# Feed-forward in blocks of 128 rows, with every step in a fixed slot behind its attention

## The chip, the cores and the metric

The kernel runs on one core of a Trainium2 chip. The metric is the device time of one execution in microseconds (us). Three executions of the kernel before took 2684.85 to 2687.27 us, with a median of 2685.37. A core has engines that run their own instruction streams in order and wait for each other by semaphores: PE (TensorE, matrix products and transposes), DVE (VectorE), ACT (ScalarE, with its function tables), POOL (GpSimd), and SP, which here issues the DMA transfers. A table line of the trace names the line of the kernel's text as L1234.

## The reference

The input `x` has 4 batches of 256 rows of 256 columns. The block has three parts, each with a residual. All values are float32.

```python
x = x + cross_attention(layernorm(x), ctx_1024)     # 16 heads of 64, 4096 keys, top 32 kept
x = x + self_attention(layernorm(x))
x = x + ffn(layernorm(x))
```

The first part takes most of the time and is not touched. The two that follow, cut to what matters:

```python
# self attention: 16 heads of 16, with its own layernorm at the end
x = x + pos_encoding
Q, K, V = x @ Wq.T + bq, x @ Wk.T + bk, x @ Wv.T + bv
attn = softmax(Q @ K.T / scale * scale_matrix)
out = (attn @ V) * out_scale @ Wo.T + bo
x = layernorm(x + out, eps_rby) * gamma_rby + ln_beta

# feed-forward, with fp4_quant_dequant in blocks of 16 columns on rows and weights (I = 704)
gate = fp4_linear(x, w_gate); y = fp4_linear(x, w_up)
h = silu(gate) * y
return fp4_linear(h, w_down)
```

`fp4_quant_dequant` divides each block of 16 values by its largest absolute value over 6, rounds to a grid of eight magnitudes and multiplies back. The attention's layernorm sees its own input `x + out`; behind it the residual is added and the layernorm of the feed-forward follows at once.

## The kernel before, in words

`cross_attention` (not shown) leaves the updated rows in `x_sb`. Then `self_attention_and_ffn` runs the rest in slots t = 0 to 47. An attention unit is 128 rows of queries with four of the 16 heads; a batch has 8 units (two halves of 128 rows with four units each), the four batches 32. Slot t holds the logits of unit t, the maximum (`largest`), the exponentials, and, one slot later, the turning of the probabilities (`turn_probs`) and the product with V (`values`); two slots later `take_values` copies the result. Logits stand in one PSUM tile, so the logits of unit t+1 wait for the exponentials of unit t.

Beside this, each slot holds a few further steps. The function `beside(t)` is a table of eight rows, one for each place u in the batch of eight slots, and PE runs through it. The loops of DVE (L1158 to L1203) and ACT (L1269 to L1306) have the same steps by hand. All further steps share two PSUM tiles: `wide` (1024 columns: Q, K, gate, up, turn_h) and `narrow` (512 columns: turn_q, V, heads, turn_o, project, turn_x, weight, down). `USE` counts the uses of each tile in the order of `beside`; a use waits until the one ahead of it has been taken (`wide_free`, `narrow_free`).

The further steps, and the functions of the engines that take them:

- for the next batch: turn_q (transposes of the rows), Q (`take_q`, DVE), K (`take_k`, ACT), V (`take_v`, DVE), `make_xq` (DVE).
- heads: transposes of the attention's result of one half; `take_heads` (DVE) divides by the sums.
- turn_o, project: the product with Wo; then `attended` (DVE, adds the residual and takes mean and variance), `deviation` (ACT, the square root), `with_residual` (DVE, normalises, adds, mean and variance again), `deviation`, `quantise_x` (DVE). All of these take a batch of 256 rows at once.
- turn_x, gate (`half_tanh` on ACT, `gated` on DVE), up (`multiplied` on DVE, which also computes the scales), `quantise_h` (DVE, rounding), turn_h (`take_h`, ACT), down (`finished`, DVE, and a store). These take one half of 128 rows.
- weight: in slots 0 to 8 DVE quantises the weights of the feed-forward in nine pieces (`quantise_weights`), PE turns them a slot later.

A batch's attention ends at slot 8b + 7; its project comes in slot 8b + 11, its first gate in 8b + 15, its last down in 8b + 23. So the last 16 slots have no attention.

`scaled` and `rounded` are chains of small DVE instructions. Each waits for the one ahead through `link`. A function of ACT needs its table: exponential and tanh are served by one table here, the square root by another, and the loads (`ACT_TABLE_LOAD`) appear in ACT's stream where the functions change; copies need none of their own.

Of the kernel before, what the change touches and what calls it, by code (L numbers as in the profile page):

```python
# [768 lines left out]
SLOTS = ALL_UNITS + 2 * UNITS  # L769
# [11 lines left out]

def beside(t):

    if t < 0:
        return [("narrow", "turn_q", 0, 0), ("wide", "Q", 0, 0), ("wide", "K", 0, 0), ("narrow", "V", 0, 0)]
    b, u = divmod(t, UNITS)
    uses = ([("wide", "up", b - 2, 0), ("narrow", "turn_q", b + 1, 0)],
            [("wide", "gate", b - 2, 1), ("narrow", "heads", b - 1, 1)],
            [("narrow", "V", b + 1, 0), ("wide", "up", b - 2, 1), ("narrow", "turn_o", b - 1, 0)],
            [("narrow", "project", b - 1, 0), ("wide", "turn_h", b - 2, 0)],  # L790
            [("wide", "Q", b + 1, 0), ("narrow", "down", b - 2, 0)],
            [("narrow", "heads", b, 0), ("wide", "K", b + 1, 0)],
            [("wide", "turn_h", b - 2, 1), ("narrow", "turn_x", b - 1, 0)],
            [("wide", "gate", b - 1, 0), ("narrow", "down", b - 2, 1)])[u]
    uses = [use for use in uses if 0 <= use[2] < B]
    if 1 <= t <= WEIGHT_PIECES:
        uses.append(("narrow", "weight", 0, t - 1))
    return uses


USE = {}
for _t in range(-1, SLOTS):
    for _use in beside(_t):
        USE[_use] = sum(use[0] == _use[0] for use in USE)


def self_attention_and_ffn(nc, ctx, x_sb, ident, out, sa_wq, sa_wk, sa_wv, sa_wo, sa_cols, sa_rows, rby, freqs, positions,
# [35 lines left out]
    qa = sb("qa", [P, I])  # L843
    qn = sb("qn", [P, I])
    scale = sb("scale", [P, I // BLK])
    inv_scale = sb("inv_scale", [P, I // BLK])
# [4 lines left out]
    stats2 = sb("stats2", [P, TT, 6])  # L851
    mv2 = sb("mv2", [P, TT, 2])
    std2 = sb("std2", [P, TT])
    rstd2 = sb("rstd2", [P, TT])
# [4 lines left out]
    turned_o = sb("turned_o", [P, 2, T])  # L859
    turned_x = sb("turned_x", [P, 2, T])  # L860
# [9 lines left out]
    o_sb = sb("o_sb", [P, TT, DM])  # L870
    y_sb = sb("y_sb", [P, 2, TT, DM])
    xf = sb("xf", [P, TT, DM])
    xfq = sb("xfq", [P, TT, DM])
    tanh_sb = sb("tanh_sb", [P, TT, I])
    h_sb = sb("h_sb", [P, TT, I])
    hq_sb = sb("hq_sb", [P, TT, I])
    hT_sb = sb("hT_sb", [P, TT, IT * P])
    x_out = sb("x_out", [P, TT, DM])

    logits = psum("logits", [P, HG * T])  # L880
# [649 lines left out]
```

## Time and profile before

| what | value |
|---|---|
| median of three executions | 2685.37 us (2684.85 to 2687.27) |
| the profiled execution | 2682.08 us, its span 2680.3 us |
| mean granted PE clock | 0.969 of the full 2.4 GHz |
| PE, DVE, ACT busy over the span | 2541.4, 2055.0, 2085.3 us |
| start of the stage that is changed | 2327.7 us from the start of the span |
| first logits of slot 0 | 2368.4 us |
| end of attention (turn_probs of the last unit) | 2599.4 us |
| end of the span | 2680.3 us |

The first 87% of the span are the cross attention, where PE is nearly always busy. The page's strip of 40 slices shows the stage that is changed in its last five: PE falls from 9 tenths to 6 to 8, and its granted clock from 9 tenths to 6 to 9:

```profile
PE   6999999999999999999999999999999999667875
PEclk9999999999999999999999999999999999876987
```

A mean over the span says nothing here on what the change is worth. The views that do are windows that cut the stage at its slots, and the timeline within it. A granted clock of 1.00 is 2.4 GHz and of 0.50 is 1.2 GHz; a window between them has stretches of both. An idle time in brackets names what ended it: `[5.80 <-DVE h_sb L1131]` is 5.80 us of waiting that the DVE instruction of L1131 ended.

### The profile page before, as it was taken

What the parts mean: (1) busy time and instruction counts of PE and PEld (TensorE: products, weight loads), DVE (VectorE), ACT (ScalarE), POOL (GpSimd) and SP (SyncE); (2) the same over time, 40 slices, a digit from 0 to 9 for tenths busy, and PEclk for the clock granted to TensorE, in tenths of its full rate; (3) what the DMA queues carried; (4) which work ended last, traced back from release to release, by engine and by line L of the source; (5) the groups of instructions that cost most, each with busy time, mean ns of one, the idle gap of its engine ahead of it and who ended that gap; (6) DMA issues with size and microseconds to landing.
All of it is one profiled execution on the core that took longest, in us unless ns stands there. A gap on an engine that the chain in (4) does not pass through costs nothing. (4 is left out here: it accounts for less than half of the span.)

```text
span 2680.3 us, 69504 instructions
## 1 busy us (share of the span) xinstructions
PE 2541.4 (95%) x26068; PEld 1818.4 (68%) x26068; DVE 2055.0 (77%) x7710; ACT 2085.3 (78%) x3166; POOL 127.8 (5%) x276
## 2 busy tenths in 40 slices
PE   6999999999999999999999999999999999667875
PEld 3677777777777777777777777777777777555653
DVE  4877777778787778877777777787877787667675
ACT  4888888888888888888888888888888887536651
POOL 0000000000000000000000000000000000100000
PEclk9999999999999999999999999999999999876987
DMA  2000000020000000110000000200000000100000
GB/s 91 8 10 9 8 9 9 9 67 7 9 7 8 9 9 8 40 40 9 8 9 8 9 9 9 67 7 9 7 9 9 8 8 6 70 1 1 5 5 8
DMA packets 43887, 42.47 MB, mean 16 GB/s; under 512 B 24032, under 2 KB 38528, under 8 KB 43648
## 3 DMA queue, kind: packets, MB, share of 16 engines
q1 hardware_dynamic: 43648, 40.18, 4.8%
q14 instruction: 198, 1.62, 0.2%
q8 instruction: 41, 0.67, 0.1%
HBM read 39.12 MB, written 1.05 MB: 15 GB/s over the span
## 5 line engine op out<-in xcount | busy, mean ns | idle before, releaser
L360 DVE MAX8 cand<-scores 128x8 f32<-128x128 f32 x4096 | 825.2, 276 | 242.2 <-issue 242.0
L404 DVE SCALAR_TENSOR_TENSOR probs<-scores,top,probs 128x1024 f32<-128x1024 f32 x512 | 646.5, 1291 | 154.4 <-POOLq L307 154.4
L500 ACT ACTIVATE probs<-scores,neg_max 128x1024 f32<-128x1024 f32 x512 | 590.0, 1163 | 1.8 <-DVE neg_max L380 1.8
L476 ACT ACTIVATE scores<-ring 128x1024 f32<-128x1024 f32 x512 | 503.9, 1024 | 15.6 <-PE ring L635 7.2
L635 PE MATMUL ring<-keys,q_x 64*128 64x512 f32 x2048 | 510.0, 617 | 5.5 <-issue 5.5
L658 PE MATMUL o_acc<-pt,values 128*64 128x128 f32 x8192 | 505.5, 276 | 0.0
L476 ACT ACTIVATE pt<-ring 128x1024 f32<-128x1024 f32 x512 | 499.4, 1041 | 5.8 <-PE ring L650 5.8
L604 PE MATMUL ring<-wv_x,ctx_sb 128*128 128x128 f32 x4096 | 492.8, 279 | 0.1
L604 PEld LDWEIGHTS ring<-wv_x,ctx_sb 128*128 128x128 f32 x4096 | 468.6, 192 | 27.4 <-issue 26.4
L596 PE MATMUL ring<-ctx_sb,wk_x 128*128 128x512 f32 x1024 | 467.9, 600 | 0.0
L658 PEld LDWEIGHTS o_acc<-pt,values 128*64 128x64 f32 x8192 | 444.0, 137 | 17.3
L650 PEld LDWEIGHTS ring<-ident,probs 64*128 64x128 f32 x8192 | 316.5, 139 | 141.6 <-issue 141.3
L635 PEld LDWEIGHTS ring<-keys,q_x 64*128 64x128 f32 x2048 | 176.9, 186 | 242.5 <-issue 233.5
L650 PE MATMUL ring<-ident,probs 64*128 64x64 f32 x8192 | 318.5, 225 | 8.9 <-issue 7.3
L596 PEld LDWEIGHTS ring<-ctx_sb,wk_x 128*128 128x128 f32 x1024 | 185.0, 191 | 202.1 <-issue 199.8
L476 ACT ACTIVATE values<-ring 128x1024 f32<-128x1024 f32 x128 | 131.2, 1025 | 169.1 <-PE ring L604 169.1
L476 ACT ACTIVATE keys<-ring 128x1024 f32<-128x1024 f32 x128 | 131.1, 1024 | 156.5 <-PE ring L596 156.5
L368 DVE MAX8 top<-cand_left 128x8 f32<-128x256 f32 x384 | 142.9, 414 | 0.0
L303 POOL TENSOR_TENSOR flag_twice<-flag_sum 1x1 f32<-1x1 f32 x64 | 11.7, 183 | 2142.2 <-ACT y_heads L518 2058.2
L500 ACT ACTIVATION_READ_ACCUMULATOR probs<-scores,neg_max 128x1 f32 x512 | 110.1, 215 | 0.0
L371 DVE MATCH_REPLACE8 cand_left<-top,cand_left 128x256 f32<-128x256 f32 x256 | 102.8, 409 | 0.0
L1263 ACT ACTIVATE e_sb<-logits,neg_top 128x256 f32<-128x256 f32 x128 | 58.8, 473 | 32.5 <-DVE neg_top L1068 32.5
(177 smaller groups left out, 1497.7 us busy)
## 6 DMA issues: line engine op xcount, KB each, us to landing
ctx_sb<-ctx_t SPq DMA_DIRECT2D x16, 1024.0 KB, 5.2
wq_x<-w_pack SPq DMA_DIRECT2D x32, 128.0 KB, 2.3
wk_x<-w_pack SPq DMA_DIRECT2D x32, 128.0 KB, 2.3
wv_x<-w_pack SPq DMA_DIRECT2D x32, 128.0 KB, 2.1
wo_x<-w_out SPq DMA_DIRECT2D x32, 128.0 KB, 2.0
x_sb<-x SPq DMA_DIRECT2D x1, 1024.0 KB, 5.4
out<-x_out SPq DMA_DIRECT2D x8, 128.0 KB, 1.7
gate_in<-w_gate SPq DMA_DIRECT2D x1, 768.0 KB, 6.2
```

The lines of the kernel that those rows point to most:

```text
L360: last = dve.max(cand[:, h, head, 8 * k:8 * k + 8], scores[:, h, head, k * GRP:(k + 1) * GRP])
L368: return dve.max(top[:, par, head, 8 * r:8 * r + 8], src)
L371: return dve.match_replace(cand_left[:, head, :], top[:, par, head, 8 * r - 8:8 * r], cand[:, par, head, :] if r == 1 else cand_left[:, he ...
L404: dve.scalar_tensor_tensor(out=probs[:, head, chunk], in0=scores[:, par, head, chunk], scalar=top[:, par, head, TOPK - 1:TOPK], in1=probs[ ...
L476: return act.activation(dst, src, ACT.Copy)
L500: act.activation(probs[:, head, chunk], scores[:, par, head, chunk], ACT.Exp, bias=neg_max[:, par, head:head + 1], scale=float(D) ** -0.5, ...
L596: last = pe.matmul(ring[slot][:, u * 512:(u + 1) * 512], wk_sb[:, c, :], ctx_sb[:, c, key:key + 512], start=(c == 0), stop=(c == 1))
L604: last = pe.matmul(ring[slot][:, i * P:(i + 1) * P], ctx_sb[:, c, key:key + P], wv_sb[:, c, :], start=(c == 0), stop=(c == 1))
L635: ins = pe.matmul(dst, q_sb[rows, h, :], keys[rows, c * CH:(c + 1) * CH], start=True, stop=not with_mask)
L650: ins = pe.transpose(ring[slot][:, half * CH + dst:half * CH + dst + D], probs[rows, head, key:key + P], ident[rows, rows])
L658: ins = pe.matmul(o_acc[par][cols, 0:P], values[:, c * (CH // P) + k, cols], pt[:, c % 4, head * CH + k * P:head * CH + (k + 1) * P], star ...
L1263: ins = act.activation(e_sb[:, t % 2, h, :], logits[:, h * T:(h + 1) * T], ACT.Exp, bias=neg_top[:, t % 2, h:h + 1], accum_out=sums[:, b % ...
```

## The change

The unit of everything behind the attention becomes a block k of 128 rows (k = 0 to 7). Every step of block k has a fixed slot behind its first attention unit at 4k: heads 4k+5, turn_o +6, project +8, norm +9, quantise_x +10, turn_x +11, gate +13, up +15, round +16, turn_h +20, down +22. The steps ahead for the next batch have fixed places too: turn_q in slot 0 of a batch, Q and the rows in 2, V in 3, K in 6. The order inside a slot is given by `PE_ORDER` for PE and by the order of the `if` lines for DVE and ACT; `values`, which was the last step of PE's slot, is now in that order and stands ahead of turn_x and weight. Slots now run from 0 to 50.

Tiles that held both halves hold one (o_sb, xf, xfq, tanh_sb, h_sb, hT_sb, turned_o, turned_x); hq_sb and mv2 keep two places, y_sb all eight. The scratch of `scaled` and `rounded` is now one for the rows (`rows_room`) and one for the hidden columns (`hidden_room`), so that a quantise_x can stand between the scaling and the rounding of another block. The scaling of a block is its own function (`scale_hidden`, in the slot of up), apart from `multiplied`. take_q moves behind `quantise_weights` in its slot.

Cut to the core:

```diff
-    uses = ([("wide", "up", b - 2, 0), ("narrow", "turn_q", b + 1, 0)],
-            [("wide", "gate", b - 2, 1), ("narrow", "heads", b - 1, 1)],
...
+STEP = {"heads": 5, "turn_o": 6, "project": 8, "norm": 9, "quantise_x": 10, "turn_x": 11, "gate": 13, "up": 15, "round": 16,
+        "turn_h": 20, "down": 22}
+
+AHEAD = {"turn_q": 0, "Q": 2, "V": 3, "K": 6, "rows": 2}
+SLOTS = (BLOCKS - 1) * HALF_UNITS + STEP["down"] + 1
+WIDE = ("gate", "up", "turn_h", "Q", "K")
+
+PE_ORDER = ("down", "V", "project", "K", "turn_q", "turn_o", "turn_h", "heads", "up", "gate", "Q", "values", "turn_x", "weight")
+
+def due(step, t):
+    k, rest = divmod(t - STEP[step], HALF_UNITS)
+    return k if rest == 0 and 0 <= k < BLOCKS else None
+
+def ahead(what, t):
+    b, rest = divmod(t - AHEAD[what], UNITS)
+    return b + 1 if rest == 0 and 1 <= b + 1 < B else None
```

```diff
-        def deviations(b):
-            y = y_sb[:, b % 2]
-            for half in range(TT):
-                ins = dve.bn_stats(stats2[:, half, :], y[:, half, :])
-            link(ins)
-            for half in range(TT):
-                ins = dve.bn_aggr(mv2[:, half, :], stats2[:, half, :])
-            ins.then_inc(var_ready, 1)
+        def deviations(k, i):
+            link(dve.bn_stats(stats2[:], y_sb[:, k, :]))
+            dve.bn_aggr(mv2[:, i, :], stats2[:]).then_inc(var_ready[i], 1)
...
-        def quantise_x(b):
-            normalise(xf, b, 1)
-            scaled(link, blocked(xf[:]), TT * DM // BLK)
-            link(rounded(link, blocked(xfq[:]), TT * DM // BLK))
+        def quantise_x(k):
+            normalise(xf[:, 0, :], k, 1)
+            scaled(link, rows_room, blocked(xf[:]))
+            rounded(link, rows_room, blocked(xfq[:]))
             dve.sem_inc(xfq_ready, 1)
```

The loop of DVE and of ACT after the change:

```diff
+            if due("project", t) is not None:
+                attended(due("project", t))
+            if due("down", t) is not None:
+                finished(due("down", t))
+            if due("round", t) is not None:
+                round_hidden(due("round", t))
+            if ahead("V", t) is not None:
+                take_v(ahead("V", t))
+            if due("up", t) is not None:
+                multiplied(due("up", t))
+            if due("heads", t) is not None:
+                take_heads(due("heads", t))
+            if due("quantise_x", t) is not None:
+                quantise_x(due("quantise_x", t))
+            if ahead("rows", t) is not None and ahead("rows", t) + 1 < B:
+                make_xq(ahead("rows", t) + 1)
+            if due("up", t) is not None:
+                scale_hidden(due("up", t))
+            if due("norm", t) is not None:
+                with_residual(due("norm", t))
+            if due("gate", t) is not None:
+                gated(due("gate", t))
             if t < WEIGHT_PIECES:
                 quantise_weights(t)
+            if ahead("Q", t) is not None:
+                take_q(ahead("Q", t))
...
+            if due("turn_o", t) is not None:
+                take_block(turned_o, "turn_o", due("turn_o", t))
+            if ahead("turn_q", t) is not None:
+                take_q_rows(ahead("turn_q", t))
+            if due("turn_h", t) is not None:
+                take_h(due("turn_h", t))
+            if due("turn_x", t) is not None:
+                take_block(turned_x, "turn_x", due("turn_x", t))
+            if due("gate", t) is not None:
+                half_tanh(due("gate", t))
+            if due("project", t) is not None:
+                deviation(due("project", t), 0)
             if 1 <= t <= WEIGHT_PIECES:
                 take_weight(t - 1)
+            if due("norm", t) is not None:
+                deviation(due("norm", t), 1)
+            if ahead("K", t) is not None:
+                take_k(ahead("K", t))
```

What this moves is seen in each engine's order of instructions. First ACT in slots 24 to 26. Before (avT_sb is take_values, eT_sb the copy of the turned probabilities, e_sb the four exponentials):

```order
L1208 ACTIVATE avT_sb<-avT_ps 128x128
L1208 ACTIVATE eT_sb<-eT_ps 128x2x8x64
L1263 ACTIVATE e_sb,sums<-logits,neg_top 128x256 x4
L1208 ACTIVATE avT_sb<-avT_ps 128x128
L1208 ACTIVATE eT_sb<-eT_ps 128x2x8x64
L1263 ACTIVATE e_sb,sums<-logits,neg_top 128x256 x4
L1242 ACTIVATE tanh_sb<-wide 128x704
L1208 ACTIVATE avT_sb<-avT_ps 128x128
L1208 ACTIVATE eT_sb<-eT_ps 128x2x8x64
L1263 ACTIVATE e_sb,sums<-logits,neg_top 128x256 x4
L1208 ACTIVATE turned_o<-narrow 128x512
```

And after, from behind the exponentials of slot 24 (std is the square root):

```order
L1239 ACT_TABLE_LOAD
L1239 ACTIVATE std<-mv,eps 128x1
L1205 ACTIVATE avT_sb<-avT_ps 128x128
L1205 ACTIVATE eT_sb<-eT_ps 128x2x8x64
L1264 ACT_TABLE_LOAD
L1264 ACTIVATE e_sb,sums<-logits,neg_top 128x256 x4
L1243 ACTIVATE tanh_sb<-wide 128x704
L1239 ACT_TABLE_LOAD
L1239 ACTIVATE std<-mv,eps 128x1
L1205 ACTIVATE avT_sb<-avT_ps 128x128
L1205 ACTIVATE eT_sb<-eT_ps 128x2x8x64
L1264 ACT_TABLE_LOAD
```

Three slots that held no root hold two roots and four table loads; before, both roots of a batch stood in slots 27 and 28. In the whole stage the loads go from 15 to 31, and of these 13 and 25 stand ahead of the last exponentials.

Next, PE behind the last unit of attention. Before, from its last `values` (the 32x128 product) on:

```order
L1449 MATMUL avT_ps<-eT_sb,v_sb 32x128 x8
L1337 MATMUL wide<-gateT,turned_x 128x512 x2
L1337 MATMUL wide<-gateT,turned_x 128x192 x2
L1395 MATMUL narrow<-ident,avT_sb 128x128 x4
L1337 MATMUL wide<-upT,turned_x 128x512 x2
L1337 MATMUL wide<-upT,turned_x 128x192 x2
L1317 MATMUL narrow<-ident,o_sb 128x128 x4
L1330 MATMUL narrow<-wo_sb,turned_o 128x256 x4
L1357 MATMUL wide<-ident,hq_sb 128x128 x5
L1357 MATMUL wide<-ident,hq_sb 64x128
L1363 MATMUL narrow<-downT,hT_sb 128x256 x6
```

After, from the same point:

```order
L1443 MATMUL avT_ps<-eT_sb,v_sb 32x128 x8
L1388 MATMUL narrow<-ident,avT_sb 128x128 x4
L1326 MATMUL wide<-gateT,turned_x 128x512 x2
L1326 MATMUL wide<-gateT,turned_x 128x192 x2
L1352 MATMUL narrow<-downT,hT_sb 128x256 x6
L1306 MATMUL narrow<-ident,o_sb 128x128 x2
L1326 MATMUL wide<-upT,turned_x 128x512 x2
L1326 MATMUL wide<-upT,turned_x 128x192 x2
L1306 MATMUL narrow<-ident,xfq 128x128 x2
L1319 MATMUL narrow<-wo_sb,turned_o 128x256 x2
L1346 MATMUL wide<-ident,hq_sb 128x128 x5
L1346 MATMUL wide<-ident,hq_sb 64x128
```

The last heads step stands ahead of the gate and no longer behind it, a down stands between gate and up, and turn_o, turn_x and project take two instructions (one block) where they took four.

## Rows read from the trace of the kernel before

**Rows 1.** Busy time by window, slots 0-7, 8-15, 16-23, 24-31 and after slot 31.
```profile
2368.40:2428.64 60.24, 42.26 (x366) 29.85 (x365) 53.01 (x99) 30.21 (x90) 1.26 (x1) 0.73 0.00 1
2428.64:2485.89 57.25, 48.61 (x405) 33.53 (x405) 33.37 (x67) 35.73 (x97) 1.26 (x1) 0.72 0.00 1
2485.89:2544.35 58.46, 51.70 (x461) 36.84 (x457) 42.52 (x75) 37.07 (x100) 1.26 (x1) 0.94 0.01 4
2544.35:2599.37 55.02, 45.31 (x416) 30.28 (x412) 38.96 (x69) 34.50 (x94) 0.00 (x0) 0.88 0.02 6
2599.37:2680.30 80.93, 47.27 (x184) 29.61 (x180) 44.77 (x82) 11.52 (x20) 0.00 (x0) 0.80 0.02 8
```

**Rows 2.** Timeline of PE in slots 19 and 20: start, duration, line, operation, idle before.
```profile
2507.27 1.99 PE L1330 MATMUL narrow<-wo_sb,turned_o 128*128 128x256 f32 x8
2509.10 0.82 PE L1357 MATMUL wide<-ident,hq_sb 128*128 128x128 f32 x6
2509.85 0.66 PE L1449 MATMUL avT_ps<-eT_sb,v_sb 128*32 128x128 f32 x16
2511.63 1.13 PE L1421 MATMUL logits<-k_sb,q_sb 32*128 32x256 f32 x8 [1.12 <-ACT e_sb L1263]
...
2513.34 3.72 PE L1323 MATMUL wide<-turned_q,wq_sb 128*128 128x256 f32 x16
2516.89 2.95 PE L1363 MATMUL narrow<-downT,hT_sb 128*128 128x256 f32 x12
```

**Rows 3.** Timeline of ACT in slots 11 to 13, the table loads.
```profile
2458.11 1.28 ACT L1238 ACT_TABLE_LOAD   x1
...
2461.01 1.28 ACT L1263 ACT_TABLE_LOAD   x1
...
2464.25 1.28 ACT L1238 ACT_TABLE_LOAD   x1
```

**Rows 4.** DVE instructions by line and form from slot 0: count, busy, mean ns, idle.
```profile
L1068 DVE TENSOR_REDUCE neg_top<-logits 128x4 f32<-128x1024 f32 x32 | 39.1, 1223 | 22.9 <-PE logits L1421 20.6 <-DVE gate_in L982 0.3
...
L982 DVE TENSOR_TENSOR hq_sb<-qn,scale 128x704 f32<-128x704 f32 x8 | 7.1, 891 | 0.3
...
L982 DVE TENSOR_TENSOR down_in<-qn,scale 128x384 f32<-128x384 f32 x1 | 0.6, 558 | 0.0
```

**Rows 5.** Timeline of DVE in the tail, one stretch without a gap.
```profile
2617.76 0.89 DVE L1137 SCALAR_TENSOR_TENSOR h_sb<-h_sb,wide 128x704 f32<-128x704 f32 x1 [5.23 <-PE wide L1337]
...
2621.43 0.69 DVE L1108 TENSOR_TENSOR y_sb<-narrow,xq_bias 128x512 f32<-128x512 f32 x1
...
2623.22 0.49 DVE L977 TENSOR_SCALAR qa<-qn 128x704 uint32<-128x704 uint32 x1
...
2627.19 0.17 DVE L1099 RECIPROCAL rstd<-std 128x2 f32<-128x2 f32 x1
...
2630.57 0.39 DVE L1150 TENSOR_TENSOR x_out<-narrow,y_sb 128x256 f32<-128x256 f32 x1
2631.10 0.17 DVE L1099 RECIPROCAL rstd<-std 128x2 f32<-128x2 f32 x1
...
2636.72 0.69 DVE L982 TENSOR_TENSOR xfq<-qn,scale 128x512 f32<-128x512 f32 x1
```

**Rows 6.** Timeline of PE in the tail: the feed matmuls and the last down projection.
```profile
2600.02 2.63 PE L1337 MATMUL wide<-upT,turned_x 128*128 128x512 f32 x8
...
2612.58 5.06 PE L1337 MATMUL wide<-upT,turned_x 128*128 128x512 f32 x8 [5.80 <-DVE h_sb L1131]
...
2639.48 5.03 PE L1337 MATMUL wide<-gateT,turned_x 128*128 128x512 f32 x8 [0.78 <-ACT turned_x L1208]
...
2673.07 4.49 PE L1363 MATMUL narrow<-downT,hT_sb 128*128 128x256 f32 x12 [1.04 <-ACT hT_sb L1208]
```

**Rows 7.** Timeline, one wait of DVE (slot 4) and one of PE (slot 8).
```profile
2402.43 1.90 DVE L1048 TENSOR_SCALAR q_sb<-wide,cols,logit_scale 128x256 f32<-128x256 f32 x4 [3.05 <-PE wide L1323]
...
2435.74 1.11 PE L1350 MATMUL narrow<-ident,down_in 128*128 128x128 f32 x4 [2.93 <-ACT turned_q L1208]
```

More of the change, by code:

```diff
@@ L776, in head_of @@
     return (v // 2 * 2 + h % 2) * (P // FPAD) + v % 2 * 2 + h // 2
+HALF_UNITS = UNITS // TT
+BLOCKS = B * TT
+STEP = {"heads": 5, "turn_o": 6, "project": 8, "norm": 9, "quantise_x": 10, "turn_x": 11, "gate": 13, "up": 15, "round": 16,
[10 more added lines that the diff above has]
+    return b + 1 if rest == 0 and 1 <= b + 1 < B else None
 def beside(t):
     if t < 0:
-        return [("narrow", "turn_q", 0, 0), ("wide", "Q", 0, 0), ("wide", "K", 0, 0), ("narrow", "V", 0, 0)]
-    b, u = divmod(t, UNITS)
-    uses = ([("wide", "up", b - 2, 0), ("narrow", "turn_q", b + 1, 0)],
-            [("wide", "gate", b - 2, 1), ("narrow", "heads", b - 1, 1)],
[L789 to L797, printed above, removed]
+        return [("turn_q", 0), ("Q", 0), ("K", 0), ("V", 0)]
+    uses = []
+    for what in PE_ORDER:
+        if what == "values":
+            at = t - 1 if 1 <= t <= ALL_UNITS else None
+        elif what == "weight":
+            at = t - 1 if 1 <= t <= WEIGHT_PIECES else None
+        else:
+            at = ahead(what, t) if what in AHEAD else due(what, t)
+        if at is not None:
+            uses.append((what, at))
     return uses
@@ L905, in self_attention_and_ffn @@
     MUL, ADD = ALU.mult, ALU.add
-    def there(b):
-        return 0 <= b < B
     def weight_piece(k):
@@ L1096, in normalise @@
[L1096 to L1105 removed]
+            dve.wait_ge(narrow_free, USE["heads", k] + 1)
+            dve.sem_inc(o_ready, 1)
@@ L1313, in turn @@
         def turn(src):
+            parts = src.shape[1]
             for c in range(2):
-                for half in range(TT):
-                    at = c * T + half * P
+                for half in range(parts):
+                    at = (c * parts + half) * P
                     ins = pe.transpose(narrow[:, at:at + P], src[:, half, c * P:(c + 1) * P], ident[:])
@@ L1327, in project_rows @@
         def project_rows(src, w):
-            for half in range(TT):
+            for half in range(src.shape[2] // P):
                 for c in range(2):
@@ L1453, in _ @@
         pe.wait_ge(consts_in, 16 * 9)
-        for use in beside(-1):
-            further(use)
+        for what, k in beside(-1):
+            further(what, k)
         for t in range(SLOTS):
@@ L1460, in _ @@
                 turn_probs(t - 1)
-            for use in beside(t):
-                further(use)
-            if 0 <= t - 1 < ALL_UNITS:
-                values(t - 1)
+            for what, k in beside(t):
+                further(what, k)
 def kernel(**inputs):
```

335 lines of the change are left out of this document (134 added, 201 removed).

## The prediction, written before the change was run

> **What bounds the kernel now.** The first 2,327 us, the cross attention, are the same text in both kernels, so I read only the stage behind. I cut it by windows, one of eight slots each, and one for what is left after the last slot of attention [rows 1]. Their lengths are 60.2, 57.3, 58.5, 55.0 and 80.9 us, 311.9 in all, behind 41 us of preparation that does not change. In the first window DVE is busy 53.0 of 60.2 us: it quantises the weights and sets the pace. In the next three PE leads (48.6, 51.7, 45.3 us). In the tail no engine does: PE 47.3 and DVE 44.8 of 80.9 us. That is a chain, handed from engine to engine, and it is where most can be won.
>
> Then the timelines, for the price of a step. On PE, start to start: logits and the turning of the probabilities 1.71, project (256 rows) 1.83, turn_h 0.75, Q 3.55, down 2.88 [rows 2]; values 0.66, of which 0.06 lies beside the next; a feed (gate or up of 128 rows) 2.63, of which 0.1 lies beside the next, at the full clock. At the low clock the same feed takes 5.0 [rows 6]. A slot holds 2.3 us of attention on PE beside its other steps. But it can't be shorter than about 4.9 us, since logits, maximum (1.22 [rows 4]), exponentials (about 1.95) and the next logits form a ring. Where ScalarE leaves the exponential's table for a square root, that ring grows: from load to load in slots 11 to 13 are 6.14 us [rows 3], without any other work of ScalarE in between than two copies and the exponentials.
>
> **The change, part by part.**
>
> *Smaller pieces on DVE.* Steps on 256 rows (attended, with_residual, quantise_x) are split into two of 128. A tensor operation of 704 columns takes 0.89 us, of 384 0.56 us [rows 4]: 1.04 ns a column and 0.16 us fixed, so 256 columns 0.43 against 0.69 us for 512. Of the gapless stretch in the tail [rows 5], the attended part took 1.79, with_residual 3.38, quantise_x 6.31 us. Their halves come to about 1.18, 2.2 and 4.35 us, so a batch pays 0.6 + 1.0 + 2.4 = 4.0 us more on DVE. Where DVE has slack (42.5 busy of 58.5 us) this costs nothing; where it doesn't, it is in the slot sums below. From the same stretch: multiply and scale 3.67, round 3.97 us.
>
> *More table loads.* The deviation is taken per block, so the stage's loads go from 15 to 31, those before the last exponentials from 13 to 25; a pair costs 2 x 1.28 = 2.6 us and the root itself, six further pairs over 15 us of ScalarE. They fall in the first and second slot of each block. There ScalarE does: the load, the root, two copies 1.3, the load, exponentials 1.95, and then take_h (0.85) or tanh (0.76): about 7.0 us a slot. PE's own work in the second slot is 2.3 + heads 0.5 + gate 2.5 = 5.3, so that slot loses 1.7; the third, with down and Q or K on PE (9 us), covers its load. The Trainium skill, "ScalarE: Activation LUTs", section "What ACT_TABLE_LOAD costs", gives 1.28 us for the load and a drain of about 1.38 us with it. By it such a ring would be near 9 us. The rows hold two loads in their 6.14 us, and the root, the copies and the exponentials fill the rest: no room for the drains.
>
> *Slots of a block, from these rows.* With the order of the new code I follow when the three engines start each slot. First (project, turn_h; round on DVE): multiply and scale of the slot before end 2.2 us into it, then 1.25 for the maximum, 1.95 for the exponentials: the next logits at 5.5 us, 6.3 where DVE is 3 us late. Attended and round follow and keep DVE until 3 us into the next slot. Second (heads, gate): ScalarE has made its root 2.4 us into it, its copies 3.7, the load 5.0, the exponentials 7.0. Third (down, turn_o): the same with tanh and the second root, 6.95; with Q or K PE decides, 9.1 (2.3 + 2.9 + 3.6 + 0.3). Fourth (up, turn_x): PE 5.1, but behind quantise_x (4.35) the maximum starts 2.7 us late: 6.05; with V 6.7 (2.3 + 1.8 + 2.5).
> Slots 24 to 31: 2 x (5.5 + 7.0 + 6.95 + 6.05) = 51.0 at the full clock, plus 2 for stretches at the low clock (0.88 was granted before): 53.0 against 55.0.
> Slots 16 to 23, with down and turn_h of only one block: 5.9 + 6.5 + 6.85 + 6.7 + 6.35 + 7.0 + 9.1 + 5.6 = 54.0, plus 2: 56.0 against 58.5.
> Slots 8 to 15: the new order puts up(0) here (2.5 us), and still DVE has only 33.4 + 4 us of work. Slots 8 to 10 stay at the low clock as before: 8.8, 7.5, 8.3; then 5.1, 4.9, 6.3, 6.95, 5.4: 53.5 against 57.3. What goes is the feed at half clock and the wait at the end (8.3 us in slot 15 before).
> Slots 0 to 7: DVE's work is unchanged, but take_q now stands behind the weights and not ahead of them, so its wait of 3.05 us for Q [rows 7] goes. 57.7 against 60.2.
>
> *The tail.* Before, gates 5 to 7, four ups, four roundings and four downs are left, and the whole 256-row part of the last batch (project to quantise_x) stands in line ahead of its first gate. After, gates and ups 5 to 7 are left, one up fewer and one down more, and each block's parts interleave. DVE: 44.8 busy, less multiply and scale 3.6, plus the halves' 4.0 and one finish 0.45, plus 2.2 left over from slot 31: 47.8, with the small gaps between instructions about 50. Walking DVE's order from the start of slot 32 at the full clock, numbers being the block and the end of each step: scale(4) 2.2, attended(6) 3.4, round(4) 7.2, heads(7) 8.3, with_residual(6) 10.5, gated(5) 11.4 (its tanh is there at 9.5), finished(3) 12.2 (down(3) ended at 11.7), quantise_x(6) 16.6, multiply and scale(5) 20.2, attended(7) 21.4, round(5) 25.3, with_residual(7) and gated(6) 28.4, finished(4) 28.9, quantise_x(7) 33.2, multiply and scale(6) 36.8, round(6) 40.7, gated(7) 41.6, finished(5) 42.1, a wait for up(7) until 44.4, multiply and scale(7) 48.0, round(7) 51.9. Up to there PE and ScalarE are late only for down(3) and up(7), since each gate is behind a turn_h that waits for the multiply of the block ahead, not for its rounding. Then finish(6), turn_h 0.8, take_h 0.9, down 3.0, finish 0.4 and the store 2.3: 59.5. The low clock: gate(7), up(7) and the last down follow thin stretches of PE, as the rows at 5.06, 5.03 and 4.49 us did [rows 6]; of 2.5 + 2.5 + 1.5, some hidden, I take 6. The tail is 65.5 against 80.9.
>
> *Sum.* 57.7 + 53.5 + 56.0 + 53.0 + 65.5 = 285.7 against 311.9: 26 us less. The profiled execution has a span of 2680.3 and a time of 2682.08 us, 1.8 around it; the median of the three runs, 2685.37, is 3.3 above that. I carry the difference over: 2685.4 - 26.2 = 2659.
>
> The unpriced items, from both sides: the low clock after the change is worth from 0 (all stretches full) to some 20 us more (all six feeds of the tail at 5.0 instead of 2.5 and four in slots 8 to 31 as well, some under cover); I take 10, as before it was 8 to 10. The halves' fixed cost could be hidden (-4) or wholly on the path (+4 a batch).
>
> **Rivals.**
> *A, the low clock eats it.* The ring of 7 us leaves PE idle in half the slots, and feeds at 5.0 instead of 2.5 us make those slots 7.5 to 8 long. Against it: in slots 16 to 23 the clock was 0.94 with waits in most slots. Six feeds more at the low clock, 15 us less gain: 2674.
> *B, the root moves into the ring for good, no change.* DVE's late starts come on top of ScalarE's ring instead of beside it: the halves of three batches (12 us), and for six blocks the load and root that I have under PE in the third slot (1.6) and the lateness of the first (0.8), 14 us. That is the whole gain: 2685. For it: DVE begins most slots 2 to 3 us late already. Against: the two longest slots of a batch are PE's own.
> *C, slower: the single narrow bank.* In slot 8 PE waited 2.93 us for turned_q, because the copy stands behind the exponentials [rows 7]. The new order puts two users of the bank in one slot four to five times a batch (project and turn_q, down and turn_o, V and turn_x, heads). If each waits 2.9 us, that is 14 us a batch, 43 in three, which beats the 26: 2702. It decides from about 1.8 us a pair. Against it: between the two stand finished, attended or take_v, which DVE does first after its maximum; I find 0.5 us for down and turn_o.
> *D, more.* PE stays at the full clock in the tail and in slots 8 to 15, and attention keeps the 0.94: 2645.
> *E, the cut does nothing in the tail,* because DVE's own 50 us start late behind slot 31: 6 us less gain, within my range.
>
> **How the numbers follow.** The forecast (with E) 0.62, its own range 2644 to 2672; A 0.14; B 0.08; C 0.08; D 0.08. The 8-in-10 range leaves out C and the end of B: 2638 to 2683. A difference of 0.2% (5 us) is what a measurement can tell. Faster: forecast, A, D and a sliver of B, 0.84; within 0.2%: most of B, 0.07; slower: C and a remainder, 0.09.
>
> **What would show it.** The window behind the last exponentials, 65 us with DVE busy over 70% of it; slots 24 to 31 at 53 us; second slots of a block at 7.0 us with PE's wait put down to the exponentials; no 3 us wait of take_q in the first eight. PE waiting at turn_o or turn_q for more than 1 us would speak for C; feeds at 5 us between slots 13 and 31 for A; slots of 8 us with DVE never idle for B. The prediction is wrong if the tail is above 72 us or the four windows of attention are not below 226 us together.

## The result, and the profile after

The kernel after takes 2651.3 us (median of 4 runs, 2649.8 to 2654.3), the kernel before on the same chip 2686.3 (2684.9 to 2687.8): a ratio of 0.9873, 95% interval 0.9862 to 0.9885. It is 1.3% faster; the forecast was 2659.

The profiled execution took 2650.19 us with a span of 2648.4. The page first, busy time by engine and two of its strips by 40 slices:

```profile
PE 2536.4 (96%) x26068; PEld 1813.6 (68%) x26068; DVE 2067.3 (78%) x7770; ACT 2109.1 (80%) x3198; POOL 128.4 (5%) x276
...
PE   6999999999999999999999999999999999948887
...
PEclk9999999999999999999999999999999999967998
```

PE is busy 96% of the span here, but the stage of the change is only the last five digits of each strip (4, 8, 8, 8, 7 and 6, 7, 9, 9, 8): the preparation and the first slots at a low clock, and a tail that is not full. In the strip of before the last digit of PE is a 5. Its windows, cut at the same five places as in [rows 1] (length, then busy time of PE, PEld, DVE, ACT and POOL with counts, the granted clock, DMA):

```profile
2367.82:2424.42 56.60, 43.80 (x367) 30.68 (x367) 52.85 (x99) 30.31 (x91) 1.26 (x1) 0.72 0.00 1
2424.42:2475.55 51.13, 44.98 (x412) 31.23 (x412) 37.91 (x84) 41.12 (x104) 1.27 (x1) 0.87 0.00 1
2475.55:2531.67 56.12, 51.14 (x440) 34.95 (x439) 44.69 (x89) 41.62 (x105) 1.27 (x1) 0.91 0.01 4
2531.67:2583.40 51.73, 43.83 (x413) 29.19 (x412) 43.02 (x87) 40.26 (x103) 0.00 (x0) 0.93 0.02 6
2583.40:2648.40 65.00, 47.43 (x188) 29.91 (x188) 46.06 (x96) 18.17 (x30) 0.00 (x0) 0.84 0.03 10
```

| window | before | forecast | after |
|---|---|---|---|
| slots 0 to 7 | 60.2 | 57.7 | 56.6 |
| slots 8 to 15 | 57.3 | 53.5 | 51.1 |
| slots 16 to 23 | 58.5 | 56.0 | 56.1 |
| slots 24 to 31 | 55.0 | 53.0 | 51.7 |
| tail | 80.9 | 65.5 | 65.0 |
| sum | 311.9 | 285.7 | 280.6 |

Half of the gain, 15.9 of 31.3 us, is the tail. There DVE has more work than before (46.1 us against 44.8) in a stretch that is 15.9 us shorter: only waiting went. The waits of the tail after (engine and line, what it waited for; us in total, times, longest):

```profile
ACT hT_sb L1205 <- PE wide L1346: 17.5, 5, 6.8
...
DVE x_out L1164 <- PE narrow L1352: 8.7, 2, 7.3
...
PE narrow L1306 <- DVEq L1138: 4.2, 2, 2.5
```

and of the tail before:

```profile
DVE h_sb L1137 <- PE wide L1337: 15.3, 4, 5.2
...
PE wide L1337 <- DVE h_sb L1131: 10.9, 2, 5.8
...
PE narrow L1317 <- DVEq L1127: 9.5, 1, 9.5
DVE h_sb L1131 <- ACT tanh_sb L1242: 7.9, 1, 7.9
```

Before, each engine waits for the others in turn: DVE for the feeds and the tanh (15.3 and 7.9 us), PE for DVE to empty the wide bank and to quantise 256 rows of x (10.9 and 9.5). After, PE waits 4.2 us for quantised rows, and DVE's largest wait is the last one, 7.3 us for the last down, which no other block can cover.

DVE's timeline in the tail shows how close the walk of the prediction came. The end of round(4), quantise_x(6), multiplied(7) and round(7), and the last wait:

```profile
2589.39 0.89 DVE L1004 TENSOR_TENSOR hq_sb<-qn_h,scale_h 128x704 f32<-128x704 f32 x1
...
2599.02 0.42 DVE L1004 TENSOR_TENSOR xfq<-qn_x,scale_x 128x256 f32<-128x256 f32 x1
...
2630.30 0.89 DVE L1148 SCALAR_TENSOR_TENSOR h_sb<-h_sb,wide 128x704 f32<-128x704 f32 x1 [2.22 <-PE wide L1326]
...
2636.95 0.89 DVE L1004 TENSOR_TENSOR hq_sb<-qn_h,scale_h 128x704 f32<-128x704 f32 x1
...
2645.74 0.42 DVE L1164 TENSOR_TENSOR x_out<-narrow,y_sb 128x256 f32<-128x256 f32 x1 [7.25 <-PE narrow L1352]
```

From the tail's start at 2583.40, round(4) ends at 6.9 (forecast 7.2) and quantise_x(6) at 16.0 (16.6). Then up(7) is late: multiplied(7) starts at 46.9, not 44.4, and round(7) ends at 54.4, not 51.9. The two PE rows behind that lateness and behind the last wait are gate(7) and the last down at the low clock (a gate at the full clock takes 2.63 us, a down about 3.0):

```profile
2619.47 5.06 PE L1326 MATMUL wide<-gateT,turned_x 128*128 128x512 f32 x8 [0.95 <-ACT hT_sb L1205]
...
2640.01 5.69 PE L1352 MATMUL narrow<-downT,hT_sb 128*128 128x256 f32 x12 [1.04 <-ACT hT_sb L1205]
```

### The profile page after: what moved, and what is told of

Its sections match the earlier page's. It is cut to its first block and busy times, and to the rows that moved or that the text cites. A ratio compares the mean times of both kernels' runs of the same rounds, so it can differ in the third digit from the quotient of the medians.

```text
span 2648.4 us, 69628 instructions
## 1 busy us (share of the span) xinstructions
PE 2536.4 (96%) x26068; PEld 1813.6 (68%) x26068; DVE 2067.3 (78%) x7770; ACT 2109.1 (80%) x3198; POOL 128.4 (5%) x276
```

## Experiments

**1. The square root left out, in the kernel after.** Both loads of a pair go with it.

```diff
-            act.activation(std2[:, i:i + 1], mv2[:, i, 1:2], ACT.Sqrt, bias=...)
+            act.activation(std2[:, i:i + 1], mv2[:, i, 1:2], ACT.Identity, bias=...)
```

> The changed kernel with the square root of the deviation left out (variance plus epsilon is passed on as it is), so that ScalarE never leaves the exponential's table behind slot 0. Theory 1 (the 12 further loads in attention lengthen the first two slots of a block, the ring of 7 us): the first and second slots fall from 6.1 and 6.5-7.4 us to about 5.5, the third without Q or K from 6.3 to 5.8; slots 8 to 31 are 8 to 12 us shorter, the tail 0 to 1: 2640 us. Rival (DVE, already 2 to 3 us late, sets these slots and the loads lie beside it): under 3 us, 2649.

Measured: 2647.7 us, ratio 0.9855 (0.9838 to 0.9871); the windows are 57.2, 48.7, 54.8, 51.0 and 65.6 us. Against the kernel after (56.6, 51.1, 56.1, 51.7, 65.0) that is 4.4 us in slots 8 to 31 and no gain elsewhere: the preparation is 2.0 us longer in this execution, the spans differ by 1.2 us (2647.2 and 2648.4), and the intervals of the two ratios overlap. The groups of the kernel after from 2424 to 2584 us, slots 8 to 31 with a few instructions at the edges, show what was removed:

```profile
L1264 ACT ACTIVATE e_sb<-logits,neg_top 128x256 f32<-128x256 f32 x97 | 44.7, 473 | 10.0 <-DVE neg_top L1089 9.9
...
L1239 ACT ACT_TABLE_LOAD x12 | 15.4, 1283 | 0.2
L1264 ACT ACT_TABLE_LOAD x12 | 15.4, 1283 | 0.2
```

and the same exponentials without the root:

```profile
L1264 ACT ACTIVATE e_sb<-logits,neg_top 128x256 f32<-128x256 f32 x100 | 46.0, 476 | 17.5 <-DVE neg_top L1089 17.5
```

Of 30.8 us of loads taken from ScalarE, 4.4 came off these slots, and 7.6 reappear as a longer wait of the exponentials for DVE's maximum (9.9 to 17.5). The 4.4 aren't the loads alone, since the clock moved too: 0.91 and 0.94 in slots 8 to 15 and 16 to 23, not 0.87 and 0.91. The ring with two loads does end a slot, but DVE is right behind it: slot 13 goes from 6.14 to 5.25 us and slot 21 from 7.81 to 6.90, where the loads and the root are worth 2.9. By the windows, the theory that the loads are what is left to gain (8 to 12 us in these slots) fell; the medians, 3.5 us apart with four runs each, would not decide it by themselves.

**2. The same edit in the kernel before.**

> The kernel before with the square root left out in the same way. It has half the loads in attention (six roots, always in slots 3 and 4 of a batch). Theory 1: slots 12 and 13 fall from 6.1 and 6.5 to about 5, slots 20, 28 and 29 by up to 1 us each: 4 to 6 us less, 2681. Rival (loads lie beside DVE): under 2 us. The difference of what the two kernels gain without roots is the price of the change's further loads: 4 to 7 us by theory 1, none by the rival.

Measured: 2684.5, ratio 0.9998 (0.9989 to 1.0008). The batch of 256 rows needs half the loads; leaving them out shortens slot 29 (6.14 to 5.05), and in the profiled execution longer slots with matmuls at the low clock take it back (18, 30 and 31: 10.01, 8.67 and 10.44 us against 8.32, 7.57 and 7.65). The theory's 4 to 6 us are outside the interval: the kernel before has at most 3 us to gain from having no loads there.

**3. All steps of the feed-forward four slots later, in the kernel after.**

```diff
-STEP = {"heads": 5, "turn_o": 6, "project": 8, ...
+STEP = {"heads": 9, "turn_o": 10, "project": 12, ...
...
-        "turn_h": 20, "down": 22}
+        "turn_h": 24, "down": 26}
```

> The changed kernel with every step of every block four slots later (heads 9 ... down 26), so that one block more is left behind the last unit of attention, all else the same. Theory 1 (the tail is DVE's own work there, in one line, plus some 10 us of waits): one block's DVE work, about 18 us, comes to the tail of 65, 83 us; attention loses one block's steps in slots 5 to 23, where it gives back 4 to 7 us; in all 11 to 14 slower, 2663. Rival (the tail got shorter because blocks overlap, and one block more hides in the others): tail 70, in all no change.

Measured: 2658.7, ratio 0.9914 (0.9893 to 0.9935), 7.5 us slower than after. Its last two windows:

```profile
2519.20:2571.48 52.28, 44.18 (x413) 29.13 (x413) 43.52 (x88) 40.24 (x103) 1.26 (x1) 0.93 0.02 6
2571.48:2654.00 82.52, 57.22 (x234) 36.67 (x234) 62.11 (x133) 23.71 (x39) 0.00 (x0) 0.90 0.03 10
```

The tail takes one block more: 16.0 us more of DVE and 17.5 us longer, as theory 1 had it (83 us). In the tail a block costs about the time that DVE needs for it. Attention gives back 10.3 us (slots 8 to 23 take 47.2 and 48.9), more than the 4 to 7 expected, so the whole costs less than the 11 to 14. A block of feed-forward costs 17.5 us in the tail and at most 10 beside attention: the clock of slots 16 to 23 is 1.00 here, not 0.91, and experiment 11 puts that at 2.6 us.

**4. take_q behind the weights, in the kernel before.** This is the part of the change that has nothing to do with blocks.

```diff
-                if there(b + 1):
-                    take_q(b + 1)
                 if there(b - 2):
                     finished(b - 2, 0)
...
                 quantise_weights(t)
+            if u == 4 and there(b + 1):
+                take_q(b + 1)
```

> The kernel before with one part of the change alone: take_q stands behind quantise_weights in its slot on DVE (slot 4 of a batch). Theory 1 (DVE's 3.05 us wait for Q in slot 4 was on the path of the weights): slots 0 to 7 are 2.5 to 3 us shorter, 57.4 instead of 60.2 us: 2683.5. Rival (the gain of 3.6 us in slots 0 to 7 came from Q and K standing elsewhere on PE, and PE's ring takes the place of the wait): below 1 us.

Measured: 2680.6, ratio 0.9985 (0.9975 to 0.9994); windows 57.1, 57.1, 58.5, 55.0, 80.9. Slots 0 to 7 get 3.2 us shorter and nothing else moves. The wait of 3.05 us in [rows 7] is gone:

```profile
2405.05 1.90 DVE L1048 TENSOR_SCALAR q_sb<-wide,cols,logit_scale 128x256 f32<-128x256 f32 x4 [0.15 <-DVE up_in L982]
```

The slots that shrink are 5 and 6, to 7.99 and 6.12 us. In the four profiles in which these slots have the code of before (before, experiments 2, 7 and 8) they take 9.78 or 9.79 and 7.52 to 7.54, although slots 2 and 4 vary by 1.7 and 1.3 us among them. The 3.2 us are nearly as much as the 3.6 that the change gains in this window; that they are the same ones is not shown, as the change moves other steps there too.

**5. turn_o ahead of down, in the kernel after.**

```diff
-PE_ORDER = ("down", "V", "project", "K", "turn_q", "turn_o", ...
+PE_ORDER = ("turn_o", "down", "V", "project", "K", "turn_q", ...
```

> The changed kernel with turn_o ahead of down in PE's order of a slot (rival C of the prediction switched on: the first user of the narrow bank in the third slot is then taken by ScalarE, behind the exponentials, and not by DVE, behind the maximum). Theory 1 (what decides is who takes the bank's first user, and how late in its slot): down starts at about 7 us in its slot instead of 2, so each of seven third slots grows by 3 to 5 us: 20 to 35 more, 2671 to 2686. Rival (the bank's turn costs the same in either order, 0.5 us a pair): within 3 us of 2651.

Measured: 2678.0, ratio 0.9971 (0.9961 to 0.9982). Slots 22, 26 and 30 go from 9.16, 6.26 and 6.58 us to 16.45, 12.37 and 13.59. The row of down in slot 22:

```profile
2525.07 5.76 PE L1352 MATMUL narrow<-downT,hT_sb 128*128 128x256 f32 x12 [4.37 <-ACT turned_o L1205]
```

PE stands 4.37 us, because the copy that empties the narrow bank is behind the exponentials on ScalarE, and then runs down at the low clock (5.76 us, where [rows 2] have 2.95). The wait (4.4) and the low clock (2.8) make up the 7.3 us of slot 22. The expectation had seven such slots at 3 to 5 us each; beside attention turn_o and down meet in three only, and each costs 6.1 to 7.3. These three slots are 20.4 of the 26.7 us that this version is slower than after; the tail is 4.9. This is rival C's mechanism, and its price is real. With down first, as the change has it, PE waits 0.52 us at turn_o in slots 26 and 30, the 0.5 that the prediction found from DVE's order. The longest wait for the narrow bank in slots 8 to 31 of the kernel after is at turn_q in slot 16, behind project:

```profile
2480.06 0.66 PE L1306 MATMUL narrow<-ident,xq 128*128 128x128 f32 x4 [1.67 <-DVE y_sb L1121]
```

That is one of the signs which the prediction had named for C (over 1 us at turn_q), in one slot and of little weight: slot 16 took 6.14 us, with 5.9 forecast.

**6. Idle matmuls in the tail, after.** They are 128x512 with unused results, put where PE stands and waits, so that the clock stays up.

```diff
             for what, k in beside(t):
+                if t > ALL_UNITS:
+                    for _ in range({"heads": 2, "turn_x": 2, "turn_o": 1, "turn_h": 4 if k == 7 else 1, "down": 1}.get(what, 0)):
+                        pe.matmul(logits[:, 0:512], upT[:, 0, 0:P], gateT[:, 0, 0:512], start=True, stop=True)
                 further(what, k)
```

> The changed kernel with idle matmuls on PE in the tail (128x512, one to four ahead of steps that wait for DVE; they write the logits' tile, which nothing reads any more), so that PE's clock stays up. Theory 1 (the low clock costs the tail the 6 us of the prediction's sum): granted clock 0.84 to above 0.95, tail 65 to 60 or 61: 2647. Rival (DVE is the tail's pace and hides the slow matmuls): clock up, tail within 1.5 us of 65.

Measured: 2649.1, ratio 0.9861 (0.9843 to 0.9879). The clock of the tail goes from 0.84 to 1.00 and its length from 65.0 to 62.5. The low clock cost about 2.5 us there, more if what the idle matmuls themselves hold up is counted:

```profile
2636.17 3.70 PE L1458 MATMUL logits<-gateT,upT 128*128 128x512 f32 x8
2639.71 0.82 PE L1346 MATMUL wide<-ident,hq_sb 128*128 128x128 f32 x6
...
2641.57 3.02 PE L1352 MATMUL narrow<-downT,hT_sb 128*128 128x256 f32 x12 [0.18 <-ACT hT_sb L1205]
```

The rounded rows are there at 2637.90, and turn_h starts at 2639.71. Slots 24 to 31, whose instructions are those of after, took 53.7 us in this execution and not 51.7, so the span is only 1.1 us shorter, and the intervals of the two ratios overlap.

**7 and 8. Idle matmuls in the tail, before,** first 14 ahead of turn_x and 7 ahead of the second up of a batch, then 9 and 4.

```diff
             for use in beside(t):
+                if t > ALL_UNITS:
+                    many = {"turn_x": 14, "turn_h": 4 if use[3] else 1, "down": 1, "up": 7 if use[3] else 1}
+                    for _ in range(many.get(use[1], 0)):
+                        pe.matmul(logits[:, 0:512], upT[:, 0, 0:P], gateT[:, 0, 0:512], start=True, stop=True)
                 further(use)
```

> The kernel before with idle matmuls in its tail in the same way. Theory 1 (of its 80.9 us some 8 are feeds and a down at half clock: 5.06, 5.03, 4.27, 4.49): clock 0.80 to above 0.95, tail 73 to 75: 2679. The gap to the changed kernel with idle matmuls is then still 12 to 14 us in the tail, which is the line of 256-row steps. Rival (the tail's gain of 16 us is mostly a matter of the clock): the gap falls to 8 us or less.

Measured: 2684.8, ratio 0.9997 (0.9987 to 1.0006); the tail stays at 80.9 at a clock of 0.99. PE was busy for 74.4 us of it: the 14 stood in front of turn_x. Its rows were quantised at 2634.72, and it began at 2639.78, against 2637.61 before. The length of this tail tells nothing of the clock's price.

> The kernel before with fewer idle matmuls in its tail than in the first try (9 ahead of turn_x and 4 ahead of the second up of a batch, not 14 and 7), so that they end before the work they stand ahead of is ready. If the low clock of the tail (0.80) costs time there, its 80.9 us become 75 to 78. If it is the waits alone that make it (the work of 256 rows in one line, DVE's chain from project to quantise_x), it stays within 1.5 us of 80.9, and the distance to the 65.0 us of the kernel after is nearly all the order of the steps.

Measured: 2680.2, ratio 0.9978 (0.9968 to 0.9987):

```profile
2603.05:2678.90 75.85, 65.44 (x248) 36.13 (x244) 44.79 (x82) 11.52 (x20) 0.00 (x0) 1.00 0.03 9
```

The tail of the kernel before is 5.1 us shorter at the full clock. With both tails there, they are 75.9 and 62.5 us: some 13.4 of the 15.9 us between the kernels are not the clock, within the 1 to 2 us that idle matmuls still hold up in each. What is left is the order of the work and its blocks; these runs do not part the two. A kernel of 256-row steps with spaced places, or of 128-row steps in the old order, was not run.

**9. The steps of a block closer together, in the kernel after.**

```diff
-STEP = {"heads": 5, "turn_o": 6, "project": 8, "norm": 9, "quantise_x": 10, "turn_x": 11, "gate": 13, "up": 15, "round": 16,
-        "turn_h": 20, "down": 22}
+STEP = {"heads": 5, "turn_o": 6, "project": 7, "norm": 8, "quantise_x": 10, "turn_x": 11, "gate": 12, "up": 13, "round": 15,
+        "turn_h": 17, "down": 18}
```

PE's order within a slot is changed with it: project ahead of V, turn_h behind the values.

> The changed kernel with its steps closer together: project 7, norm 8, quantise_x 10, turn_x 11, gate 12, up 13, round 15, turn_h 17, down 18 (project ahead of V, turn_h behind values in PE's order). What is left for DVE behind slot 31 is one attended, one round and one finish less, 5.6 us. Theory 1 (the tail is DVE's line, attention has room for it): tail 60 to 61, attention the same within 2 us: 2647. Rival (DVE's fourth slot, now with attended and round, 7 us, sets the ring of attention): tail 60, attention 5 longer, 2652.

Measured: 2691.8, ratio 1.0027 (1.0016 to 1.0039), slower than before. Its tail and the waits in it:

```profile
2600.45:2688.20 87.75, 57.09 (x166) 34.06 (x166) 42.35 (x87) 17.10 (x28) 0.00 (x0) 0.67 0.02 6
```

```profile
ACT hT_sb L1205 <- PE wide L1346: 30.9, 4, 11.5
DVE x_out L1164 <- PE narrow L1352: 20.5, 4, 8.5
```

DVE has 3.7 us less to do than in the tail of after, and it lasts 22.8 us longer. The rounded rows are waited for 30.9 us, not 17.5, and the finish 20.5, not 8.7. So a tail is not simply DVE's line, as I had it. Gate, tanh, gated, up, multiplied, round and turn_h of one block wait for each other. Near the end PE runs gate(7), up(7) and then the turn_h of block 6:

```profile
2652.01 5.03 PE L1326 MATMUL wide<-gateT,turned_x 128*128 128x512 f32 x8 [0.57 <-ACT turned_x L1205]
2658.81 5.06 PE L1326 MATMUL wide<-upT,turned_x 128*128 128x512 f32 x8 [1.77 <-DVE h_sb L1142]
2664.93 1.54 PE L1346 MATMUL wide<-ident,hq_sb 128*128 128x128 f32 x6 [1.06 <-DVE h_sb L1148]
```

No other block's work stands between gate and up here, where the kernel after has a down, and both are at the low clock. Block 6 was rounded at 2654.59 and its turn_h begins at 2664.93, 10.3 us later (7.1 in the kernel after), since it stands behind up(7).

The tail is not the whole loss. Slots 8 to 15, 16 to 23 and 24 to 31 take 59.3, 62.8 and 55.2 us, 18.2 more than in after, where both expectations had at most 5. In slot 8 PE stands 4.7 us at a weight piece for the copy of turned_q, a wait like rival C's. Places and PE's order were changed at once, so how much of either loss is the spacing alone is not shown.

**10. The same with idle matmuls in the tail.**

> The steps of a block closer together, as in the run before that took 87.8 us in the tail at a clock of 0.67, now with idle matmuls in the tail. If the low clock made that tail long, it comes down to 75 or less. If it is the chain through the wide bank (gate, tanh, gated, up, multiplied, round, turn_h, each waiting for the one before, with nothing of another block beside it), it stays above 80: feeds at 2.6 instead of 5 us on a chain of six feeds give back 6 us at most.

Measured: 2680.3, ratio 0.9981 (0.9971 to 0.9991). Its last window:

```profile
2603.75:2679.20 75.45, 58.61 (x194) 31.32 (x192) 41.58 (x86) 16.42 (x27) 0.00 (x0) 0.88 0.02 7
```

The tail is 12.3 us shorter, just above the 75 of the first expectation and well below the 80 of the second. The low clock was worth at least these 12.3 of the 22.8 us, twice the 6 that I had allowed. I had priced six feeds alone, but the downs are slow as well (4.7 to 5.7 us in experiment 9). 13.0 us against the 62.5 of after with idle matmuls remain; part of them may still be the clock, as 0.88 isn't the full one, and the rest goes with the handing over. The low clock comes with the waits: a tail with more of them has the lower clock (0.67 against 0.84).

**11 and 12. Idle matmuls in the slots of attention too, after.** They are 128x384, 35 in all, and not 26 as the expectation has it (three ahead of turn_q, two and three ahead of the weight pieces in slots 3 and 6, one to four ahead of the logits of eleven slots), beside those of experiment 6. Ahead of the idle matmuls at turn_q, PE also waits until the turned probabilities are copied, as they write that tile. The twelfth run leaves out the five ahead of weight pieces.

```diff
+        def idle(n):
+            for _ in range(n):
+                pe.matmul(eT_ps[:, 0:384], wk_sb[:, 0, 0:P], wk_sb[:, 0, 0:384], start=True, stop=True)
...
             if t < ALL_UNITS:
+                idle({1: 4, 4: 1, 5: 1, 10: 2, 12: 1, 13: 2, 14: 1, 21: 4, 25: 4, 28: 3, 30: 1}.get(t, 0))
                 unit_logits(t)
```

> The kernel after with 26 idle matmuls (128x384, their results unused) in the slots of attention, where the tensor engine stood and waited (ahead of the logits of slots 1, 4, 5, 10, 12, 13, 14, 21, 25, 28 and 30, of turn_q, and of the weight pieces 3 and 6), beside the idle matmuls of the tail as in the run before. The windows of the kernel after have 0.72, 0.87, 0.91 and 0.93 granted. Theory: low-clock stretches cost time in slots 8 to 31: the clock goes to 0.95 and more from slot 8 on, slots 8 to 31 give back 4 to 8 us of their 159, slots 0 to 7 at most 1 (DVE paces them), the tail 62.5, about 2643 in all. Rival: the idle matmuls come in the way of the real ones by as much, or the low clock lies beside other engines' work there: 2647 to 2650.

Measured: 2647.8, ratio 0.9866 (0.9849 to 0.9882):

```profile
2369.22:2427.95 58.73, 46.14 (x390) 31.44 (x389) 53.50 (x101) 30.32 (x91) 1.27 (x1) 0.85 0.00 1
2427.95:2477.71 49.76, 45.69 (x430) 30.69 (x430) 37.07 (x82) 40.95 (x104) 1.27 (x1) 1.00 0.01 1
2477.71:2531.24 53.53, 51.19 (x453) 35.01 (x452) 44.26 (x89) 41.41 (x105) 1.28 (x1) 1.00 0.01 4
2531.24:2582.64 51.40, 46.43 (x429) 30.09 (x429) 42.93 (x88) 40.03 (x103) 0.00 (x0) 1.00 0.02 6
```

With the full clock from slot 8 on, slots 8 to 31 give back 4.3 us (1.4, 2.6 and 0.3), the low end of what was expected; slots 0 to 7 lose 2.1.

> The run before without the five idle matmuls ahead of the weight pieces in slots 3 and 6; in slot 6 they stood 2.2 us behind a K at the low clock (5.01 us), with the wait for the maximum behind them, and the slot went from 8.6 to 11.4 us. All others stay. Theory: slots 0 to 7 come back to 56.6, the rest stays at 49.8, 53.5, 51.4 and 62.5: 274 us in all against 280.6 of the kernel after, about 2644 as a median. Rival: with fewer idle matmuls the low clock reaches into slots 8 to 10 again (8.8 us in slot 8), 51 there, and slots 0 to 7 stay above 58: then it is 2648, no better.

Measured: 2648.1, the rival's time, ratio 0.9866 (0.9849 to 0.9883); windows 56.6, 51.6, 53.5, 53.1, 62.5. The first is back, as the theory had it, but the clock in slots 8 to 15 and 24 to 31 is 0.94 and 0.97, and slot 29 takes 8.64 us instead of 6.96 with the same instructions. Where a low stretch falls changes with small shifts ahead of it. The three versions with idle matmuls are between 2647.8 and 2649.1 us, 2 to 3.5 below the kernel after, and their intervals overlap its own. The spans agree in sign (2647.3, 2645.1 and 2646.1 against 2648.4), but a gain over after is not shown.

## Why the prediction came out as it did

It said 2659 and the time is 2651.3: the direction and the main term, the tail, held, and the miss of 7.9 us (from 2659.2, before rounding) has three parts. The windows came to 280.6 instead of 285.7 (5.1). The preparation ahead of slot 0 is 0.6 shorter. And the carry from the profiled execution to the median was the third: the profiled run of before stood 3.3 us under its median, that of after stands 1.1 under (2650.19 against 2651.26), 2.2 us. A single profiled run is a draw like any other; its distance to the median does not belong to the kernel.

*The tail, 65.5 forecast, 65.0 measured.* The walk along DVE's order holds within 0.6 us up to round(6), which ends 40.75 us into the tail (forecast 40.7). The sizes that it used were right: the 256-column operation estimated at 0.43 us takes 0.42. The 6 us for the low clock were put on gate(7), up(7) and the last down, and two of the three came as named: gate(7) took 5.06 us and round(7) ended 2.5 us late by it, and the last down took 5.69, some 2.7 over its full-clock time. up(7) had the full clock (2.63); gate(6) took 4.43, under cover of DVE. So 5.2 us are seen, and experiment 6 gives back 2.5 of them, net of what its idle matmuls hold up. But the reason behind the walk was too narrow. I had the blocks' steps wait for DVE alone; experiment 9 shows that this holds only while other blocks stand between them.

*Slots 8 to 15, 53.5 forecast, 51.1 measured: the term that was mis-sized.* I took slots 8 to 10 at the low clock as before (8.8, 7.5, 8.3). They measure 8.85, 6.42 and 7.65, since the clock rises within slot 9, and the window's clock is 0.87, not 0.72:

```profile
2424.42 2.08 PE L1415 MATMUL logits<-k_sb,q_sb 32*128 32x256 f32 x8 [0.30 <-ACT e_sb L1264]
...
2431.19 1.10 PE L1443 MATMUL avT_ps<-eT_sb,v_sb 128*32 128x128 f32 x16
...
2433.27 1.42 PE L1415 MATMUL logits<-k_sb,q_sb 32*128 32x256 f32 x8
2434.61 0.71 PE L1429 MATMUL eT_ps<-ident,e_sb 64*128 64x64 f32 x16
...
2439.69 1.13 PE L1415 MATMUL logits<-k_sb,q_sb 32*128 32x256 f32 x8 [1.41 <-ACT e_sb L1264]
```

The logits fall from 2.08 us in slot 8 to 1.13 in slot 10. That is 1.7 of the 2.4 us. Another 0.25 is a slip: the eight terms of this window add up to 53.25 and not 53.5. The other slots are within 0.4 each. Why the clock rises earlier here is not shown.

*Slots 16 to 23, 56.0 and 56.1,* agree as a sum, not slot by slot. Slots 17 and 21 took 8.43 and 7.81 where I had 6.5 and 7.0; at the full clock (experiment 11) they take 6.42 and 6.25. The 2 us that I put on for the low clock were 2.6. That 56.0 came so near 56.1 is luck by half a us: the sum at the full clock was 54.0, where experiment 11 has 53.5.

*Slots 24 to 31, 53.0 and 51.7.* The second slot of a block was given 7.0 us; slots 25 and 29 measure 7.44 and 6.47, and in slot 25 PE waits 2.05 us for the exponentials, as named. The two loads around the root are there at the expected place, with the copy ahead of each:

```profile
2537.64 0.86 ACT L1205 ACTIVATE hT_sb<-wide 128x640 f32<-128x640 f32 x2
2538.51 1.28 ACT L1239 ACT_TABLE_LOAD   x1
2539.81 0.30 ACT L1239 ACTIVATE std<-mv,eps 128x1 f32<-128x1 f32 x1
...
2540.17 1.02 ACT L1205 ACTIVATE eT_sb<-eT_ps 128x1024 f32<-128x1024 f32 x1
2541.20 1.28 ACT L1264 ACT_TABLE_LOAD   x1
2542.50 0.47 ACT L1264 ACTIVATE e_sb<-logits,neg_top 128x256 f32<-128x256 f32 x1
```

Each load starts 0.01 us behind the end of the copy ahead of it, and the operation behind it 1.30 us later. The Trainium skill, "ScalarE: Activation LUTs", section "What ACT_TABLE_LOAD costs", adds a drain of about 1.38 us to the load; in these rows there is none, as the prediction had read it from [rows 3]. The sum at the full clock was right within 0.4 us: experiment 11 has 51.4 for this window at a clock of 1.00, with 51.0 forecast. What was too large is the 2 us for the low clock, which cost 0.3 here. Single slots were off by up to 0.7 us both ways, the first ones too short (6.14 and 5.63 where I had 5.5), so the sum owes something to luck.

*Slots 0 to 7, 57.7 and 56.6.* The move of take_q was worth 3.2 us by itself (experiment 4) where I had 2.5 for the window; in the kernel after its wait for Q is 0.16 us.

*The rivals.* A (low clock eats it, 2674) and D (full clock everywhere, 2645) were about the clock. Neither's condition came about: no feed in slots 13 to 31 took over 4.1 us, and the clock was 0.87 in slots 8 to 15 and 0.84 in the tail. Experiments 6 and 11 price the low clock that was left at 4.3 us in slots 8 to 31 and about 2.5 in the tail. B (the loads fill the ring for good, 2685) is excluded by the time itself, and experiment 1 shows that 30.8 us of loads are worth 4.4 us or less. C (the narrow bank, 2702) did not come beyond one wait of 1.67 us, but experiment 5 shows that it lay one swap in PE's order away.

## What to carry to other kernels

When engines hand work to each other in a chain, the places of the steps can decide over the size of the piece: with blocks of 128 rows both times, other places and another order in PE's slots took some 40 us more, and the 35 that the change had gained were gone. Leave room for other pieces in between, and walk the busiest engine's order through the end of the program to see what is late. Price a stall by what comes next behind it, not by its own length; 30.8 us of table loads were worth 4.4 at most. And look at who empties a shared bank: with the copy behind a long group on its engine, a swap of two entries cost 27 of the 35 us that the change had gained.

## What the runs showed that was not expected

- Idle matmuls raised the granted clock of a stretch from 0.84 to 1.00 (tail of after) and from 0.80 to 1.00 (tail of before), and these tails were 2.5 and 5.1 us shorter. Where they outlast the wait, they cost time: 1.8 us ahead of the last turn_h in experiment 6, 5.1 us ahead of turn_x in experiment 7, and five of them in slots 3 and 6 went with 2.1 us on slots 0 to 7.
- In the compact version the low clock (0.67) was worth at least 12.3 us of a tail of 87.8. It stretches every matmul on the chain, downs and transposes as well, and not the feeds alone.
- The same instructions in the same order can take 6.96 or 8.64 us in one slot (slot 29 of experiments 11 and 12), by where the low clock falls. And slots 0 to 7 of the kernel before, with the same code, took 60.2 us in one run and 63.2 in another (experiment 8). Differences of under 2 us between single slots of two profiled runs say little. Slots 5 and 6, on which experiment 4's 3.2 us rest, do not vary so, and its timed interval (ratio below 0.9994) agrees.
